# A gated network's element-wise work redistributed between VectorE and GpSimd, with output products interleaved among gate and up products

### What is the reference?

```python
# x: [4, 1024, 512]
x = x + attention(layernorm(x), Wq, bq, Wk, bk, Wv, bv, Wo, bo)
xn = layernorm(x)
# w = value * scale, one scale for 128 inputs and one output; I = 1408
gate_up = einsum('bsh,oh->bso', xn, w_gu)      # w_gu: [2816, 512]
gate, up = gate_up[..., :I], gate_up[..., I:]
h = silu(gate) * up
y = einsum('bsi,hi->bsh', h, w_down)           # w_down: [512, 1408]
x = x + y / sqrt(mean(y * y, axis=-1) + 1e-6)
```

### What does the change do?

- GpSimd: the up-gate multiplication (`multiply_h`) and the low half (`low_h`) move from VectorE to it; its two output additions for each tile are gone, with the buffer `down_part` and the semaphore `y_added`.
- VectorE: all four output sums of a tile, straight from PSUM.
- ScalarE: it no longer copies odd output products; SiLU and the rounding stand at other places of its order.
- Order of the products: the four gate products come first, then the four up products, and one output product follows each two of them (at a batch's end two output products stand together, behind the transposes of y).

```diff
@@ -1113,13 +1113,18 @@
     uses = []
     for n in range(TILES_F + LAG_F):
-        if n < TILES_F:
-            uses += [("gate_up", n, m) for m in range(2 * GROUPS)]
-        if n >= LAG_F:
-            done = n - LAG_F
-            if done % FI == 0 and done:
-                uses += [("y", done // FI - 1, q) for q in range(Y_PAIRS)]
-            uses += [("down", done, j) for j in range(KT)]
+        down = n - LAG_F
+        rows = [("y", down // FI - 1, q) for q in range(Y_PAIRS)] if down % FI == 0 and down else []
+        for m in range(0, 2 * GROUPS, 2):
+            if n < TILES_F:
+                uses += [("gate_up", n, m), ("gate_up", n, m + 1)]
+            if rows:
+                uses += rows[:2]
+                rows = rows[2:]
+                if rows:
+                    continue
+            if down >= 0:
+                uses += [("down", down, j) for j in ((0, 1) if down % FI == 0 and down and m == 2 else (m // 2,))]
     return uses + [("y", BATCH - 1, q) for q in range(Y_PAIRS)]
@@ -1130,11 +1135,10 @@
     uses = ffn_uses()
     ring = Ring(uses, SLOTS)
     X_SLOTS = 6
-    DOWN_SLOTS = 3
     out_tiles = out.rearrange("b (t p) f -> (b t) p f", p=P)
-    WHICH = (0, 0, 1, 1, 0, 0, 1, 1)
-    GROUP = (0, 1, 0, 1, 2, 3, 2, 3)
+    WHICH = (0, 0, 0, 0, 1, 1, 1, 1)
+    GROUP = (0, 1, 2, 3, 0, 1, 2, 3)
     ctx = ExitStack()
     with ctx:
...
...
@@ -1185,14 +1187,6 @@
         def wait_emptied(eng, use):
             eng.wait_ge(emptied[ring.bank[use]], ring.turn[use] + 1)
-        def added(n, j):
-
-
-            return (n // FI * (FI - 1) + n % FI - 1) * 2 + j // 2 + 1
-
-        def on_gpsimd(j):
-            return j % 2 == 1
-
         def x_slot(n, k):
             return (n // FI * KT + k) % X_SLOTS
@@ -1200,9 +1194,7 @@
             return consts_of["gu"](GROUP[m], n % FI + FI * WHICH[m])
         def part_of(n, m):
-            if WHICH[m]:
-                return up_a[:, n % 2] if m < 4 else up_b[:, n % 2]
-            return (gate_a if m < 4 else gate_b)[:, n % 2]
+            return ((gate_a, gate_b), (up_a, up_b))[WHICH[m]][GROUP[m] // 2][:, n % 2]
         def flat(slot):
             return psum[:, slot].rearrange("p a t -> p (a t)")
@@ -1218,7 +1210,7 @@
                 if use >= X_SLOTS:
                     before = use - X_SLOTS
-                    last = ("gate_up", before // KT * FI + FI - 1, (2, 3, 6, 7)[before % KT])
+                    last = ("gate_up", before // KT * FI + FI - 1, KT + before % KT)
                     sp.wait_ge(products_done, done(last))
                 sp.dma_start(x_parts[:, s].bitcast(f32), x_parts_scratch[c][:, :, k, :]).then_inc(x_loaded[s], 16)
@@ -1259,27 +1251,36 @@
                 nc.gpsimd.tensor_tensor(inv_rms[:, c % 2, r:r + 2], mean_square[:, c % 2, r:r + 2],
                                         minus_half[:, 0:2], ALU.pow).then_inc(inv_rms_ready, 1)
+            def multiply_h(n):
+                pool.wait_ge(silu_ready, n + 1)
+                pool.wait_ge(up_sum_ready, n + 1)
+                nc.gpsimd.tensor_tensor(up_a[:, n % 2], gate_a[:, n % 2], up_a[:, n % 2], ALU.mult
+                                        ).then_inc(h_ready, 1)
+
+            def low_h(n):
+                pool.wait_ge(h_high_ready, n + 1)
+                if n >= 2:
+                    pool.wait_ge(products_done, done(("down", n - 2, KT - 1)))
+                nc.gpsimd.tensor_tensor(h_low[:, n % 2], up_a[:, n % 2], h_high[:, n % 2].bitcast(f32), ALU.subtract
+                                        ).then_inc(h_low_ready, 1)
+
             for use in uses:
                 if use[0] == "gate_up":
                     _, n, m = use
-                    if m == 5:
+                    if m == 3:
                         wait_emptied(pool, use)
                         nc.gpsimd.tensor_tensor(gate_a[:, n % 2], gate_a[:, n % 2], gate_b[:, n % 2], ALU.add
                                                 ).then_inc(gate_sum_ready, 1)
+                    if m == 4 and n:
+                        low_h(n - 1)
                     if m == 7:
                         wait_emptied(pool, use)
                         nc.gpsimd.tensor_tensor(up_a[:, n % 2], up_a[:, n % 2], up_b[:, n % 2], ALU.add
                                                 ).then_inc(up_sum_ready, 1)
+                        multiply_h(n)
                     if n // FI and (n % FI, m) in RMS_AT:
                         inverse_rms(n // FI - 1, 2 * RMS_AT.index((n % FI, m)))
-                if use[0] == "down":
-                    _, n, j = use
-                    if on_gpsimd(j) and n % FI:
-                        wait_emptied(pool, use)
-                        if n % FI > 1:
-                            pool.wait_ge(y_added, added(n - 1, j))
-                        nc.gpsimd.tensor_tensor(yT[:, j, :], yT[:, j, :], down_part[:, added(n, j) % DOWN_SLOTS],
-                                                ALU.add).then_inc(y_added, 1)
+            low_h(TILES_F - 1)
             for q in range(Y_PAIRS):
                 inverse_rms(BATCH - 1, 2 * q)
@@ -1318,40 +1319,19 @@
                     _, n, m = use
                     if m % 2 == 0:
-                        if m == 0 and n >= 2:
-                            act.wait_ge(h_ready, n - 2 + 1)
-                        if m == 2 and n >= 2:
-                            act.wait_ge(h_low_ready, n - 2 + 1)
-                        if m == 4 and n >= 2:
-                            act.wait_ge(gate_sum_ready, n - 2 + 1)
-                        if m == 6 and n >= 2:
-                            act.wait_ge(up_sum_ready, n - 2 + 1)
+                        if n >= 2:
+                            act.wait_ge((h_ready, gate_sum_ready, h_low_ready, up_sum_ready)[m // 2], n - 2 + 1)
                         act.wait_ge(products_done, done(use))
                         nc.scalar.activation(part_of(n, m), flat(bank), ACT.Copy,
                                              scale=group_scale(n, m)).then_inc(emptied[bank], 1)
-                    if m == 4 and n:
+                    if m == 2 and n:
                         round_h(n - 1)
-                    if m == 7 and n < LAG_F:
+                    if m == 5:
                         silu(n)
                     if n // FI and (n % FI, m) in SQUARE_AT:
                         square_y(n // FI - 1, SQUARE_AT.index((n % FI, m)))
-                if use[0] == "down":
-                    _, n, j = use
-                    if on_gpsimd(j):
-                        act.wait_ge(products_done, done(use))
-                        if n % FI == 0:
-                            target = yT[:, j, :]
-                        else:
-                            number = added(n, j)
-                            target = down_part[:, number % DOWN_SLOTS]
-                            if number > DOWN_SLOTS:
-                                act.wait_ge(y_added, number - DOWN_SLOTS)
-                        nc.scalar.activation(target, flat(bank), ACT.Copy, scale=consts_of["down"](n % FI, j)
-                                             ).then_inc(emptied[bank], 1)
-                    if j == 1 and n + LAG_F < TILES_F:
-                        silu(n + LAG_F)
-                    if n == TILES_F - 2 and j == KT - 1:
-                        round_h(TILES_F - 1)
+                if use == ("gate_up", TILES_F - 1, 2 * GROUPS - 1):
+                    round_h(TILES_F - 1)
                 if use[0] == "y":
                     copy_y(use[1], use[2])
                     if use[1] == BATCH - 1:
@@ -1360,19 +1340,6 @@
         @block.vector
         def _(dve):
-            def multiply_h(n):
-                dve.wait_ge(silu_ready, n + 1)
-                dve.wait_ge(up_sum_ready, n + 1)
-                nc.vector.tensor_tensor(up_a[:, n % 2], gate_a[:, n % 2], up_a[:, n % 2], ALU.mult
-                                        ).then_inc(h_ready, 1)
-
-            def low_h(n):
-                dve.wait_ge(h_high_ready, n + 1)
-                if n >= 2:
-                    dve.wait_ge(products_done, done(("down", n - 2, KT - 1)))
-                nc.vector.tensor_tensor(h_low[:, n % 2], up_a[:, n % 2], h_high[:, n % 2].bitcast(f32), ALU.subtract
-                                        ).then_inc(h_low_ready, 1)
-
             def add_eps(c, r):
                 dve.wait_ge(square_ready, c * ST + r + 2)
                 nc.vector.tensor_scalar(mean_square[:, c % 2, r:r + 2], square_sum[:, c % 2, r:r + 2], RMS_EPS, None,
@@ -1395,10 +1362,6 @@
                         dve.wait_ge(products_done, done(use))
                         nc.vector.scalar_tensor_tensor(part_of(n, m), flat(bank), group_scale(n, m), part_of(n, m),
                                                        ALU.mult, ALU.add).then_inc(emptied[bank], 1)
-                    if m == 1 and n:
-                        multiply_h(n - 1)
-                    if m == 7 and n:
-                        low_h(n - 1)
                     if n // FI:
```

(32 more changed lines are left out.)

### What did one profiled run look like?

How to read it: one execution, slowest core, us unless ns; L and a number is a source line. 1 busy time by engine, 2 the same in 40 slices (tenths; PEclk the granted TensorE clock), 3 DMA queues, 4 the chain that set the end, 5 groups by cost and what they waited for, 6 DMA issues and landing times. The chain is left out here.

```text
span 1902.9 us, 20058 instructions
## 1 busy us (share of the span) xinstructions
PE 1639.5 (86%) x6342; PEld 864.8 (45%) x6342; DVE 1352.6 (71%) x1309; ACT 1062.2 (56%) x1187; POOL 1094.2 (58%) x550
## 2 busy tenths in 40 slices
PE   2999999999999999989999987588888888788774
PEld 2433334333333433333434332266666666666563
DVE  6267775667764667775566785268988898988986
ACT  2256764446663446664456762156666557567564
POOL 0037554556663555654556677037776776776775
PEclk7999999999999999999999988799999999999997
DMA  8201010123010132010022011470001110210201
GB/s 293 73 17 35 28 45 17 45 84 95 29 45 19 34 94 90 28 51 6 21 79 78 8 38 45 137 288 1 33 35 50 62 66 23 89 67 1 71 18 66
DMA packets 85060, 114.39 MB, mean 60 GB/s; under 512 B 12242, under 2 KB 45530, under 8 KB 84954
## 3 DMA queue, kind: packets, MB, share of 16 engines
q1 hardware_dynamic: 84954, 113.07, 17.8%
HBM read 70.59 MB, written 42.33 MB: 59 GB/s over the span
## 5 line engine op out<-in xcount | busy, mean ns | idle before, releaser
L593 POOL TENSOR_TENSOR part_sum<-part_sum,probs 128x1024 f32<-128x1024 f32 x192 | 453.7, 2363 | 243.4 <-ACT probs L702 231.0
L1444 PE MATMUL ffn_psum<-x_parts,w 128*128 128x512 f32 x1408 | 351.2, 403 | 124.0 <-DVE yT L1417 53.0
L698 ACT ACTIVATE probs<-score_psum 128x1024 f32<-128x1024 f32 x256 | 249.5, 1023 | 274.3 <-PE score_psum L1048 272.8
L1444 PEld LDWEIGHTS ffn_psum<-x_parts,w 128*128 128x128 f32 x1408 | 262.4, 191 | 211.7 <-DVE yT L1417 68.7
L827 DVE TENSOR_TENSOR probs<-probs,max_psum 128x1024 f32<-128x1024 f32 x256 | 299.1, 1209 | 61.5 <-PE max_psum L1066 49.0
L816 DVE TENSOR_TENSOR run_max<-score_psum,run_max 128x1024 f32<-128x1024 f32 x192 | 234.6, 1222 | 99.3 <-ACT probs L698 92.1
L1048 PE MATMUL score_psum<-qT,kT 64*128 64x512 f32 x1024 | 269.6, 643 | 31.4 <-DVE run_max L816 27.8
L702 ACT ACTIVATE probs<-probs 128x1024 f32<-128x1024 f32 x256 | 262.1, 1060 | 57.6 <-DVE probs L827 54.2
L1004 PE MATMUL general_psum<-probs,v 128*64 128x512 f32 x1024 | 238.0, 607 | 14.2 <-DVE x_out L860 8.1
L1267 POOL TENSOR_TENSOR gate_a<-gate_a,gate_b 128x1024 f32<-128x1024 f32 x44 | 109.7, 2492 | 207.0 <-DVE gate_b L1396 207.0
L589 POOL TENSOR_TENSOR part_sum<-probs 128x1024 f32<-128x1024 f32 x32 | 75.5, 2359 | 263.9 <-PE general_psum L1013 189.3
(11 more groups left out here) (105 smaller groups left out, 2105.2 us busy)
## 6 DMA issues: line engine op xcount, KB each, us to landing
x_parts_scratch<-x_parts SPq DMA_DIRECT2D x64, 256.0 KB, 2.8
x_parts<-x_parts_scratch SPq DMA_DIRECT2D x16, 1024.0 KB, 7.1
x_in<-in_L_attn_x_dram SPq DMA_DIRECT2D x48, 256.0 KB, 2.7
ffn_values<-stage SPq DMA_DIRECT2D x33, 256.0 KB, 3.4
w<-ffn_values SPq DMA_DIRECT2D x11, 768.0 KB, 19.5
residual<-in_L_attn_x_dram SPq DMA_DIRECT2D x32, 256.0 KB, 3.4
x_scratch<-x_out SPq DMA_DIRECT2D x32, 256.0 KB, 2.6
residual<-x_scratch SPq DMA_DIRECT2D x32, 256.0 KB, 4.0
```

The source lines that it names most:

```text
L593: nc.gpsimd.tensor_tensor(part_sum[:], part_sum[:], probs[:, c % 2, t], ALU.add).then_inc(part_sum_step, 1)
L698: nc.scalar.activation(probs[:, c % 2, t], score_psum[:, g % 2], ACT.Copy).then_inc(raw_done, 1)
L1444: last = nc.tensor.matmul(psum[:, bank, half, :], w[:, i, WHICH[m] * KT + k, :], x_parts[:, x_slot(n, k), part, half * NC:(half + 1) * NC] ...
```

### How long did it take before?

| | before |
|---|---|
| time, median of 3 (lowest to highest) | 1902.77 us (1902.51 to 1904.71) |
| profiled execution: its own time / its span | 1904.65 us / 1902.9 us |
| busy over the span: PE, DVE, ACT, POOL | 86%, 71%, 56%, 58% |
| busy in the network from 1300 to 1800 us: PE, DVE, ACT, POOL | 411, 442, 318, 360 us of 500 |
| granted TensorE clock, mean over the span | 0.959 of full speed |

### Did it help?

Faster: a run takes 4.7% less time than it did.

| | before | after |
|---|---|---|
| time, median (lowest to highest) | 1903.15 us (1902.51 to 1904.71) | 1812.95 us (1811.32 to 1817.57) |
| ratio, 95% interval | 1 | 0.9529 (0.951 to 0.9548) |
| span of the profiled execution | 1902.9 us | 1812.0 us |
| busy over the span: PE, DVE, ACT, POOL | 86%, 71%, 56%, 58% | 90%, 70%, 54%, 59% |
| granted TensorE clock, mean | 0.959 | 0.957 |

The change makes the kernel 4.7% faster. The attention stage is as it was: the network's first matmul starts at 1240.1 us before and 1240.5 us after, so the difference lies in the gated network.

A forecast was written before the change was run, and what follows sets the result against it. VectorE paced the gated network; afterwards all engines would be near or below TensorE's 11.1 us plus transposes. At 12.1 us per tile, 2.2 us less on 44 tiles is 97 us, about 3 given back: 1809 us, range 1785 to 1848 us.

The forecast's parts named there:

- The sum: Gated network: a tile goes from 14.3 to 12.1 us; 2.2 us less on 44 tiles is 97 us.
- TensorE's bound: Gated network: 48 products of a tile at 0.23 us each take 11.1 us when TensorE isn't held, plus the transposes.
- overlap with VectorE's SBUF-only operations: GpSimd's up sum takes 3.31 us against the output add's 2.40 through this overlap; without it, four operations take 9.6 us.
- their whole durations (2.74 and 2.11 us) as VectorE's work: Per tile VectorE loses multiply and low half, takes two more output sums at 1.27 us each: 2.3 us less.
- GpSimd's new operations: GpSimd's multiply and low half, taken at 2.4 us each like its adds; four operations make 9.6 us a tile.
- The case for a slower kernel: GpSimd's multiply and subtraction much dearer than adds: mean 3.6 us, 14.8 us a tile, about 1922 us; slower 0.04.
- ScalarE's rounding waits for GpSimd's multiply: ScalarE's rounding waits for GpSimd's up sum and multiply in a row, which eats part of the slack; no separate size.
- the interleaved order: Order of products in the gated network: spreads the evacuations, so a PSUM slot is mostly free in turn; no separate size.
- the RMS tiles: Tiles with RMS work in the gated network: they overload VectorE for a while; no separate size.
- The end of the kernel: The last tile's chain through GpSimd gives back about 3 us.

### Why was the prediction right?

- **The time.** 1809 us was forecast and 1812.95 measured. The sum was 2.2 us less for each of 44 tiles, to 12.1 us a tile; from the fourth tile on, the 40 distances average 14.5 us before and 12.2 us after. The mean is made up otherwise than the sum said: it took 1 us a tile above TensorE's bound without a row for it, and the runs show nothing of that in plain tiles (those without a finished batch's transposes and RMS work) and all of it around the ends of the batches. That the two come to the same mean is partly luck.
- **The main cause** is that the two VectorE operations which held up GpSimd and were held up by it, the up-gate multiply and the low half, left VectorE. With the old order of the products kept, the new division of work and SiLU placed after ScalarE's last copy of a tile, the kernel took 1803.8 us (ratio 0.9469, interval 0.945 to 0.9488), even less than the change as made (1812.95 us). With the new order of the products and the old division of work it took 1913.8 us, and 1908.2 us with the low half placed earlier: no gain at all.
- **VectorE and GpSimd hold each other up.** The prediction took the 3.31 us of the up sum against the 2.40 us of the output add for overlap with VectorE's SBUF-only operations. That was right, but it works both ways, and a part of the reason given was wrong: the output adds do not run only beside sums from PSUM. One of the two runs beside VectorE's multiply; it came first and kept its time, and the multiply paid. Timeline of both engines in the kernel before:

```profile
1483.91 0.73 DVE L1385 SCALAR_TENSOR_TENSOR y<-y,inv_rms,residual 128x512 f32<-128x512 f32 x1
...
1484.07 2.85 POOL L1267 TENSOR_TENSOR gate_a<-gate_a,gate_b 128x1024 f32<-128x1024 f32 x1 [4.87 <-DVE gate_b L1396]
...
1485.77 2.24 DVE L1373 TENSOR_TENSOR h_low<-up_a,h_high 128x1024 fp32r<-128x1024 f32 x1
...
1486.87 3.36 POOL L1271 TENSOR_TENSOR up_a<-up_a,up_b 128x1024 f32<-128x1024 f32 x1
...
1490.20 4.76 POOL L1281 TENSOR_TENSOR yT<-yT,down_part 128x1024 f32<-128x1024 f32 x2
...
1492.89 3.15 DVE L1366 TENSOR_TENSOR up_a<-gate_a,up_a 128x1024 f32<-128x1024 f32 x1
```

  GpSimd's gate sum starts just behind an RMS step of VectorE with two SBUF inputs, which ends at 1484.64, and takes 2.85 us instead of 2.4. VectorE's low half starts at 1485.77 while GpSimd's gate sum runs until 1486.92, and ends at 1488.01, 1.09 us after that. GpSimd's up sum starts at 1486.87, beside the low half, and ends at 1490.23, 2.22 us after the low half. VectorE's multiply starts at 1492.89 beside an output add that ends at 1494.96, and ends at 1496.04, 1.08 us later. Each time nearly all of the second one's work was done after the first had ended. VectorE's sums from PSUM stayed at 1.27 us in all this. In a plain tile of the kernel before the two operations took 3.14 and 2.19 us of VectorE's time; two output sums in their place take 2.5 us. Undisturbed, the two take 1.21 us each, 2.4 us together: so they did with the new order and the old division of work. So what VectorE wins by the exchange is waiting and not work, where the prediction counted their whole durations (2.74 and 2.11 us) as VectorE's work. The price of the waiting by itself: with GpSimd's output adds left out of the kernel before and VectorE's list of work unchanged, its multiply fell to 1.21 us, the tile from 14.0 to 12.2 us and the kernel to 1843.3 us, 60 us less.
  The Trainium skill, page "SBUF — State Buffer", section "Who interferes with whom", says that the port pair shared by VectorE and GpSimd is an exclusive lock, that a VectorE instruction with two SBUF inputs contends with a GpSimd instruction that reads SBUF, that the order of issue decides which of the two blocks, and that a VectorE instruction with at most one SBUF input, outside the two-port modes, does not contend. The trace agrees: 1.08 and 1.09 us after the first had ended, and 1.27 us for the sums from PSUM.
- **GpSimd's new operations** were taken at an add's price, 2.4 us. They measured 2.46 us (multiply) and 2.42 us (low half). The case for a slower kernel, a mean of 3.6 us, did not come (its own terms, 0.5 us more on 44 tiles, give 1925 us and not 1922). The Trainium skill, page "GPSIMD Engine Reference", section "4.1 Engine selection", advises VectorE for element-wise work since GpSimd is about half as fast with two inputs. The trace agrees on the ratio (2.41 against 1.21 us), yet here GpSimd had the time and VectorE had not.
- **TensorE's bound** of 11.1 us plus transposes held: 11.05 us on average in a plain tile. What the prediction counts there as 48 products are the 48 matmuls of a tile's 12 products. ScalarE's rounding waits for GpSimd's multiply, as forecast, 38.2 us in 400 (30 times, up to 1.6 us), and it cost nothing in plain tiles.
- **The step that missed: the interleaved order.** The prediction said that it spreads the evacuations, so that a slot is free when its turn comes. No gain of the whole kernel comes from it: the old order with a later SiLU is 9 us faster than the new one. Its plain tile is 0.25 us longer (11.3 against 11.05), but an inner batch end costs 10.2 us there against 15.1. What the new order does is to bear ScalarE's early SiLU. With the old order and SiLU at its new early place, ScalarE stood 1.76 us in a tile for GpSimd's gate sum, VectorE 2.54 us for ScalarE, and the kernel took 1878.7 us. The new order with the later SiLU was not run.
- **Where a part of the gain went: the batch ends.** A plain tile lost 2.95 us, more than the 2.2 us forecast as the mean, and 8.6 us came back at each of three batch ends (15.1 us of extra time against 6.5 before). The prediction named the RMS tiles but gave them no price. 3.8 us of the 15.1 are the tile with the 32 transposes, 14.9 us against 11.05; 16 transposes took 1.9 us there. Before, when TensorE's gate and up matmuls were kept waiting for 88.8 us in 500, the tile that bears the transposes took 15.6 us against 14.0, only 1.6 us more. 3.4 us is the last RMS step, which has two SBUF inputs and meets GpSimd's denser work, as the timeline after shows:

```profile
1441.19 2.39 POOL L1264 TENSOR_TENSOR h_low<-up_a,h_high 128x1024 fp32r<-128x1024 f32 x1
...
1441.51 2.62 DVE L1352 SCALAR_TENSOR_TENSOR y<-y,inv_rms,residual 128x512 f32<-128x512 f32 x1
...
1444.06 1.27 DVE L1379 SCALAR_TENSOR_TENSOR yT<-ffn_psum,consts,yT 128x1024 f32<-128x1024 f32 x1
...
1445.38 2.12 PE L1402 MATMUL ffn_psum<-x_parts,w 128*128 128x512 f32 x8 [2.17 <-DVE yT L1379]
```

  It took 2.62 us, where in the kernel before all 32 of these steps took 0.73 to 0.75 us; the output sum behind it came late, and TensorE stood 2.17 us. With that step cut to 2 columns the kernel took 1800.7 us, 12 us less, of which the 40 tile distances show 9.3. The rest, some 8 us a batch end, is not settled; ScalarE's eight squares and VectorE's small additions fall in the same tiles.
- **The end of the kernel** was forecast to give back 3 us through GpSimd. No such cost shows: TensorE's wait for the last low half is 5.9 us after and 6.2 us before, and its wait for the last output sums ahead of the final transposes fell from 3.9 us (for GpSimd) to 1.5 us (for VectorE).

### What carries over to other kernels?

Look at what one operation takes in company: where the same operation has two durations (2.4 and 3.3 us, 1.2 and 3.1 us), two engines hold each other up, and giving one of them all operations with two SBUF inputs can pay although it is the slower one for them (2.41 against 1.21 us here). Count then each engine's work in a tile against the engine that should bound it, and look separately at the tiles that carry extra work, since they give back what the plain ones win. In an engine that works in order, put a step that waits for another engine behind the steps that others wait for: that one move was worth 75 us here (1878.7 to 1803.8 us).

### What did the runs show of the hardware?

Which of the two engines pays depends on who comes second. In the kernel before VectorE's multiply paid most (3.14 us, 1.21 us in other company); with the new order and the old division the same multiply took 1.22 us and GpSimd's two sums 3.3 us instead of 2.4. GpSimd's add, multiply and subtraction of 128x1024 float32 took the same, 2.41 to 2.46 us, and beside VectorE's sums from PSUM neither engine's time changed. Small operations wait as well: VectorE's addition on 128x2 elements took 0.15 us, and up to 2.32 us when it came while GpSimd was adding.
